# Value projections of 128 tokens by 512 weight columns, in groups of four units

**Profiler page.** One profiled execution on the slowest core, in us unless ns is written; L12 is line 12 of the kernel. 1 busy time (PEld: TensorE's weight loads), 2 busy tenths in 40 slices (PEclk: granted clock), 3 DMA queues, 4 the chain that ended last, 5 costly groups with the idle time before them and its releaser, 6 DMA issues.

```text
span 1847.5 us, 37822 instructions
## 1 busy us (share of the span) xinstructions
PE 1833.6 (99%) x15260; PEld 1580.0 (86%) x15260; DVE 1089.4 (59%) x1774; ACT 686.3 (37%) x1761; POOL 955.5 (52%) x758
## 2 busy tenths in 40 slices
PE   9999999999999999999999999999999999999999
PEld 7899988899998888888878888888888888888887
DVE  5444467433346465333457676786676887777673
ACT  4322233322233233333346556555555422222221
POOL 5767688766668888778735334333333121111110
PEclk9999999999999999999999999999999999999999
DMA  5555566644455554467658878798787650000000
GB/s 183 198 173 185 192 203 201 211 143 161 142 188 189 183 186 165 165 219 244 230 206 359 339 277 319 301 377 347 274 328 292 249 200 25 26 25 23 24 12 18
DMA packets 131293, 359.51 MB, mean 195 GB/s; under 512 B 12080, under 2 KB 53424, under 8 KB 120624
## 3 DMA queue, kind: packets, MB, share of 16 engines
q1 hardware_dynamic: 131120, 357.09, 53.9%
HBM read 229.11 MB, written 127.93 MB: 193 GB/s over the span
## 4 chain that ended last, share of the span: by engine, by line
PE 79%; DVE 2%; DMA 1%; ACT 1%; issue 1%; POOL 0%; DVEq 0%; SPq 0%; ACTq 0%
PE bank L1488 23%; PE bank L1490 22%; PE bank L1489 22%; PE bank L1589 3%; PE bank L1553 3%; PE bank L1569 2%; PE bank L1702 1%; PE bank L1679 1%; DMA x_tile<-in_x 1%; ACT scores L891 0%; PE bank L1658 0%; DMA ln_x<-in_x 0%; DVE attn_sum L1296 0%; DVE attn_t_lo L1268 0%; POOL wv_s_lo L751 0%
## 5 line engine op out<-in xcount | busy, mean ns | idle before, releaser
L1488 PE MATMUL bank<-tokens_hi,wkq_hi 128*128 128x512 f32 x888 | 346.8, 391 | 1.5 <-DVE tokens_lo L1063 0.8
L1489 PE MATMUL bank<-tokens_lo,wkq_hi 128*128 128x512 f32 x888 | 345.7, 389 | 0.0
L1490 PE MATMUL bank<-tokens_hi,wkq_lo 128*128 128x512 f32 x888 | 345.5, 389 | 0.0
L751 POOL TENSOR_TENSOR wkq_lo<-raw_wkq,wkq_hi 128x768 fp32r<-128x768 f32 x126 | 278.6, 2232 | 122.3 <-ACT wkq_hi L856 122.3
L1488 PE MATMUL bank<-wv_s_hi,tokens_hi 128*128 128x256 f32 x896 | 253.8, 283 | 1.5 <-POOL wv_s_lo L751 1.5
L1490 PE MATMUL bank<-wv_s_hi,tokens_lo 128*128 128x256 f32 x896 | 253.6, 283 | 0.0
L1489 PE MATMUL bank<-wv_s_lo,tokens_hi 128*128 128x256 f32 x896 | 253.6, 283 | 0.0
L1488 PE MATMUL bank<-wo_hi,attn_t_hi 128*128 128x512 f32 x512 | 205.7, 402 | 1.2 <-DVE attn_t_lo L1268 1.2
L1488 PEld LDWEIGHTS bank<-tokens_hi,wkq_hi 128*128 128x128 f32 x888 | 166.7, 188 | 39.3 <-DVE c L1113 3.0
L1490 PE MATMUL bank<-wo_hi,attn_t_lo 128*128 128x512 f32 x512 | 199.8, 390 | 0.0
L1489 PE MATMUL bank<-wo_lo,attn_t_hi 128*128 128x512 f32 x512 | 199.3, 389 | 0.0
(11 more groups left out here) (148 smaller groups left out, 3688.4 us busy)
## 6 DMA issues: line engine op xcount, KB each, us to landing
k_t<-c SPq DMA_DIRECT2D x128, 256.0 KB, 2.4
v_by_token<-c SPq DMA_DIRECT2D x128, 256.0 KB, 2.3
q_t<-c SPq DMA_DIRECT2D x128, 256.0 KB, 2.3
kt<-k_t SPq DMA_DIRECT2D x16, 2048.0 KB, 9.7
qt<-q_t SPq DMA_DIRECT2D x16, 2048.0 KB, 14.2
v<-v_by_token SPq DMA_DIRECT2D x16, 2048.0 KB, 12.8
raw_wkq<-in_wk SPq DMA_DIRECT2D x32, 512.0 KB, 4.1
raw_wv<-in_wv SPq DMA_DIRECT2D x16, 1024.0 KB, 5.4
```

The lines of the kernel that those rows point to most:

```text
L751: pool.tensor_tensor(lo, job_raw(r)[:, a:b, :], hi.bitcast(F32), ALU.subtract)\
L1488: pe.matmul(o, a[0], b[0], start=first_mm, stop=False, skip_group_check=not grouped)
L1489: pe.matmul(o, a[0], b[1], start=False, stop=False, skip_group_check=not grouped)
L1490: return pe.matmul(o, a[1], b[0], start=False, stop=last_mm, skip_group_check=not grouped)
```

**Timings so far.**

| what | value |
|---|---|
| median of 3 runs (lowest to highest) | 1851.08 us (1849.33 to 1852.5) |
| the profiled execution's own time | 1849.7 us |
| its span in the profile | 1847.5 us |
| TensorE busy | 1833.6 us (99%) |
| VectorE, ScalarE, GpSimd busy | 1089.4, 686.3, 955.5 us |
| granted TensorE clock | 1.0 |

**Reference program.**

```python
x = 32 x 64 tokens, D = 512; ctx = 32 x 64 context tokens; H = 32 heads of DH = 128
q = layernorm(x) @ Wq      # 512 -> 4096
k = ctx @ Wk
v = ctx @ Wv               # <- the change acts here
probs = softmax(where(mask, q k^T / sqrt(DH) + bias, -inf))
x = x + tanh(g0) * ((probs v) @ Wo)
x = x + tanh(g1) * sparse_ffn(layernorm(x))
```

**Patch.** A value unit is now 128 tokens by 512 weight columns. Its weights are those of two loads; four units (a quad) use the same weights, and the 16 value units of a half are four quads with two key units between them. There is one buffer of value weights in each half instead of two of half its size. The value sums of GpSimd are spread over the units ahead of the quad, those of the first quad of the second half two units further ahead; VectorE, which made two of the 16 sets of sums, makes none. The low parts of the value weights move from GpSimd to VectorE: the first of a pair stands behind u3, the second behind c21, in the unit before the quad (part 1) and in the one before that (part 0; one earlier still for the very first quad). The raw tokens get two buffers and are split in fewer units, and a value store writes 512 consecutive columns per token. The diff, cut to its core:

```diff
-UNITS = ([("k", 0, u) for u in range(6)] + [("v", 0, u) for u in range(16)] +
-         [("k", 0, u) for u in range(6, 16)] + [("k", 1, u) for u in range(4)] +
...
+QUAD = 4
+
+
+def with_quads(half, first):
+
+
+    out, u = [("k", half, k) for k in range(first)], first
+    for quad in range(4):
+        out += [("v", half, QUAD * quad + t) for t in range(QUAD)]
+        more = 2 if quad < 3 else 16 - u
+        out += [("k", half, k) for k in range(u, u + more)]
+        u += more
+    return out
...
+UNITS = (with_quads(0, 5) + with_quads(1, 4) +
          [("q", 0, u) for u in range(16)] + [("q", 1, u) for u in range(16)])
 NU = len(UNITS)
...
-V_UNITS = [n for n, u in enumerate(UNITS) if u[0] == "v" and u[2] % 2 == 0]
+V_UNITS = [n for n, u in enumerate(UNITS) if u[0] == "v" and u[2] % QUAD == 0 for _ in range(2)]
+V_END = [max(n for n, u in enumerate(UNITS) if u[:2] == ("v", half)) + 1 for half in range(2)]
...
+def job_at(r):
+
+
+    f, is_v, i = JOBS[r]
+    if not is_v:
+        if f < 5:
+            return (1, 2, 3, 3) if f == 4 else (0, 0, 1, 1)
+        if any(UNITS[f - k][0] == "v" for k in (1, 2)):
+            return f - 4, f - 4, f - 3, f - 3
+        return f - 2, f - 2, f - 1, f - 1
+    if i < 2:
+        return -1, f - 3 + i, f - 3, f - 1
+    if i in (8, 9):
+        return f - 7 + 2 * (i - 8), f - 6 + 2 * (i - 8), f - 2, f - 1
+    return f - 5, f - 4 + i % 2, f - 2, f - 1
+
+
+BY_POOL = sorted(range(2, len(JOBS)), key=lambda r: (job_at(r)[1], r))
+V_EARLY = [(r, 0) for r in V_JOB[2:]]
+HI_ORDER = [(0, 0), (1, 0), (0, 1), (1, 1)] + sorted(
+    ((r, part) for r in range(2, len(JOBS)) for part in range(2)), key=lambda q: (job_at(q[0])[2 + q[1]], q not in V_EARLY, q))
+LO_DVE = [(r, part) for r, part in HI_ORDER if r in V_JOB]
+LO_POOL = [q for q in HI_ORDER if q not in LO_DVE]
...
-SET_FROM = {1: 22, 2: 52, 3: 64}
-SET_FREE = {1: 22, 2: 52, 3: 64}
+SET_FREE = {1: V_END[0], 2: V_END[1], 3: 64}
+SET_FROM = {1: V_END[0], 2: V_END[1], 3: 66}
+TOKEN_LEAD = 4
+HI_STEPS = (((0, 0), (0, 1)), ((0, 2), (1, 0)), ((1, 1), (1, 2)))
+LO_STEPS = {(0, 1): (0, 0), (1, 0): (0, 1), (1, 1): (0, 2), (2, 0): (1, 0), (2, 1): (1, 1), (3, 0): (1, 2)}
...
-        vw = [[[at(f"wv_s{i}{j}_{n}", [P, 7, 2, 256], F32R, kb + 28 * j + 14 * k)
-                for k, n in enumerate(("hi", "lo"))] for j in range(2)] for i, kb in enumerate((60, 4))]
+        vw = [[at(f"wv_s{i}_{n}", [P, 7, 2, 512], F32R, kb + 28 * k) for k, n in enumerate(("hi", "lo"))]
+              for i, kb in enumerate((60, 4))]
...
-        kraw = [at(f"raw_wkq{i}", [P, 8, 256], F32, 160 + 8 * i) for i in range(2)]
+        kraw = [at(f"raw_wkq{i}", [P, 8, 256], F32, 206 + 8 * i) for i in range(2)]
...
-        def job_dest_free(r):
+        def job_dest_free(r, part):
             f, is_v, i = JOBS[r]
             if not is_v:
                 return (pe_p[3], KQ_UNITS[i - 2] + 1) if i >= 2 else None
             if i % 8 >= 2:
-                return pe_p[3], V_UNITS[i - 2] + 2
+                return pe_p[3 if part else 4], V_UNITS[i - 2] + QUAD
             return (pe_p[3], 32) if i >= 8 else (dve_xlo, 6)
...
                 if is_v:
-                    if i in (0, 8):
-                        sp.wait_ge(dve_xlo, 6 * (1 + i // 8))
-                    sp.dma_start(vraw[i % 2][:, 0:4, :], wv[u // 2].rearrange("p (a b) -> p a b", a=4))\
+                    if i in (8, 9):
+                        sp.wait_ge(dve_xlo, 9 + 3 * (i - 8))
+                    sp.dma_start(vraw[i % 2][:, 0:4, :], wv[i % 8].rearrange("p (a b) -> p a b", a=4))\
                         .then_inc(vraw_in[i % 2], 16)
...
                 if kind == "v":
-                    t = 4 * j + 2 * (u % 2)
-                    dst = v_d[half * G + u // 2, :, t:t + 2, i, :]
-                    sp.dma_start(dst, o[:, :].rearrange("q (t e) -> q t e", t=2)).then_inc(o_out[c][n % 2], 16)
+                    dst = v_d[half * G + 2 * (u // QUAD) + i, :, 4 * j + u % QUAD, :]
+                    sp.dma_start(dst, o[:, :]).then_inc(o_out[c][n % 2], 16)
...
+                    for part in range(2):
+                        if job_at(r)[2 + part] == n and (r, part) in LO_POOL:
+                            lo_part(r, part)
...
-                for r in range(2, len(JOBS)):
-                    if job_at(r)[0] == n and r not in BY_DVE:
+                for r in BY_POOL:
+                    if job_at(r)[1] == n:
                         sums(r)
...
-                act.activation(hi, job_raw(r)[:, a:b, :], ACT.Copy).then_inc(act_whi, 1)
+                if job_dest_free(r, part) and (r in V_JOB or not part):
+                    act.wait_ge(*job_dest_free(r, part))
+                act.activation(hi, job_raw(r)[:, a:b, :].rearrange("p a (c w) -> p a c w", c=2), ACT.Copy)\
+                    .then_inc(act_whi, 1)
...
             for n in range(NU):
+                for r in V_JOB:
+                    if job_at(r)[2] == n and JOBS[r][2] >= 2:
+                        hi_part(r, 0)
                 if n >= 2:
...
                 for r in range(2, len(JOBS)):
-                    _, a, b = job_at(r)
-                    if a == n:
-                        hi_part(r, 0)
-                    if b == n:
-                        hi_part(r, 1)
+                    for part in range(2):
+                        if job_at(r)[2 + part] == n and not (r in V_JOB[2:] and part == 0):
+                            hi_part(r, part)
...
+            def weight_lo(r, part):
+                dve.wait_ge(*hi_part_done(r, part))
+                a, b = ((1, 4), (4, 8))[part]
+                hi, lo = (t[:, a - 1:b - 1, :, :] for t in job_dest(r))
+                dve.tensor_tensor(lo, job_raw(r)[:, a:b, :].rearrange("p a (c w) -> p a c w", c=2),
+                                  hi.bitcast(F32), ALU.subtract).then_inc(dve_wlo, 1)
...
-                for q in BY_DVE:
-                    if job_at(q)[0] == n - 1:
-                        weight_sums(q)
...
                     ln_transpose(t)
+                for r, part in LO_DVE:
+                    if job_at(r)[2 + part] == n and JOBS[r][2] % 2 == 0:
+                        weight_lo(r, part)
...
                 sum_c21(n)
+                for r, part in LO_DVE:
+                    if job_at(r)[2 + part] == n and JOBS[r][2] % 2:
+                        weight_lo(r, part)
...
-                job = JOB_OF[n] if n in JOB_OF else JOB_OF[n - 1]
+                if kind == "v":
+                    half_jobs = V_JOB[8 * half + 2 * (u // QUAD):8 * half + 2 * (u // QUAD) + 2]
+                    parts_of = half_jobs if u % QUAD == 0 else []
+                else:
+                    parts_of = [KQ_JOB[n]]
...
+                    for r in parts_of:
+                        pe.wait_ge(*lo_part_done(r, 0))
...
+                    for r in parts_of:
+                        pe.wait_ge(*lo_part_done(r, 1))
...
                 if kind == "v":
-                    for t in range(2):
-                        cols = slice((2 * (u % 2) + t) * P, (2 * (u % 2) + t + 1) * P)
-                        for c in range(2):
-                            mm = three(o[:, t * 256:(t + 1) * 256], hi_lo(tokens, full, XI[m], c, cols),
-                                       hi_lo(weights, full, WI[m], c, full),
-                                       first_of_bank and t == 0 and c == 0, c == 1, False)
+                    cols = slice(u % QUAD * P, (u % QUAD + 1) * P)
+                    for c in range(2):
+                        mm = three(o[:, :], hi_lo(tokens, full, XI[m], c, cols), hi_lo(weights, full, WI[m], c, full),
+                                   first_of_bank and c == 0, c == 1, False)
```

More of the change, by code:

```diff
@@ L35 @@
 KQ_UNITS = [n for n, u in enumerate(UNITS) if u[0] != "v"]
-V_UNITS = [n for n, u in enumerate(UNITS) if u[0] == "v" and u[2] % 2 == 0]
+V_UNITS = [n for n, u in enumerate(UNITS) if u[0] == "v" and u[2] % QUAD == 0 for _ in range(2)]
+V_END = [max(n for n, u in enumerate(UNITS) if u[:2] == ("v", half)) + 1 for half in range(2)]
 JOBS = sorted([(n, False, i) for i, n in enumerate(KQ_UNITS)] + [(n, True, i) for i, n in enumerate(V_UNITS)])
-JOB_OF = {f: r for r, (f, _, _) in enumerate(JOBS)}
-BY_DVE = [JOB_OF[V_UNITS[0]], JOB_OF[V_UNITS[8]]]
+KQ_JOB = {f: r for r, (f, is_v, _) in enumerate(JOBS) if not is_v}
+V_JOB = [r for r, (_, is_v, _) in enumerate(JOBS) if is_v]
+def job_at(r):
[17 more added lines that the diff above has]
+LO_POOL = [q for q in HI_ORDER if q not in LO_DVE]
 XI = {1: 0, 2: 1, 3: 2, 4: 6, 5: 3, 6: 4, 7: 5}
@@ L144, in build @@
     with ExitStack() as whole:
-        arena_kb = 207
+        arena_kb = 222
         base = (nc.sbuf_base + 31) // 32 * 32
@@ L188, in build @@
               for i, kb in enumerate((4, 60))]
-        vw = [[[at(f"wv_s{i}{j}_{n}", [P, 7, 2, 256], F32R, kb + 28 * j + 14 * k)
-                for k, n in enumerate(("hi", "lo"))] for j in range(2)] for i, kb in enumerate((60, 4))]
```

(117 more changed lines are left out.)

25 lines of the change are left out of this document (9 added, 16 removed).

**Forecast.** TensorE, streaming matmuls without a gap, was taken to bound the projections. From 1851.1 us, 17.9 came off for the pace and 5 were added for waits, giving 1838 us, range 1831 to 1845.

**After the run.** The kernel now needs 0.52% less time.

The changed kernel takes 1841.12 us (median of 4 runs, 1840.69 to 1842.1) against 1850.96 us before (4 runs): 9.84 us less, a ratio of 0.9948, 95% interval 0.993 to 0.9965. The forecast was 1838 us, 1831 to 1845. The profiled executions took 1849.7 us before and 1842.1 us after.

What follows compares the result with a forecast made beforehand.

Steps and rivals of the forecast that it cites:

- the 5 us of the forecast: Added waits in the projections: 5 us in the sum, with 4 to 6 us estimated for eight quads.
- the pace: Value units on TensorE: each goes from 10.08 to 9.52 us at the key pace, 17.9 us less over 32 units.
- Eight quads wait for the last low part: Before product 6, each quad waits 0.5 to 0.8 us for VectorE's second low part, eight quads 4 to 6 us.
- GpSimd's value sums: Two sums per weight set, 5.2 us, fit with half a microsecond spare; perhaps a few tenths lost near second half's first quad.
- The token changes stay about as they were: Token work in the projections: claimed about unchanged, with no size given.
- The way to the other side: Late low parts and high parts chain, each of eight quads loses over 3 us: 1857 us; chance of slower 0.05.

**Why the prediction was right, and where its sum was off.**

The main cause is the width of the matmul. A value unit of 84 matmuls of 256 columns, which start 0.120 us apart, became one of 42 matmuls of 512 columns, which start 0.2267 us apart. With only the width put back, 256 columns in the otherwise changed kernel, the time went from 1841.12 to 1858.91 us: the columns are worth 17.8 us. The kernel gained 9.84 us, since the other parts of the change gave the rest back in waits of TensorE. These waits came to 10.0 us more than before, twice the 5 us of the forecast; the time fell inside the forecast's range because the pace was right and the range left 7 us on either side.

- **The pace: 17.9 us forecast, 17.8 measured.** Twice the columns take not twice the 120.0 ns but 226.7, 13.3 ns less: that much of a matmul with its weight load does not depend on the width, and 32 x 42 = 1344 fewer of them save 17.9 us. The Trainium skill (TensorE: Matmul & The Clock Gate, section Back-to-back issue gap) gives N/2.4 + 2.5 ns for the distance of starts of a matmul by itself; by that the saving would be an estimated 3.4 us. For a stream of weight loads and matmuls the same section has about 131 ns at 512 columns. The rows differ from both, and the measurement decides: 120.0 and 226.7 ns here, not 109 and 216, nor 131.
- **Eight quads wait for the last low part, which VectorE makes behind c21, 4 to 6 us forecast: 4.7 us measured** (0.86 us once, 0.55 us seven times). With both low parts of a pair made behind u3, TensorE had no wait for them at all, but waited for c22 instead, 0.6 us in each of six quads; the kernel took 1845.88 us in its one run. So it was VectorE's order, as forecast.
- **GpSimd's value sums, forecast to fit into the units with half a microsecond to spare and a few tenths lost: the mis-sized term.** The key units lost 4.9 us, 3.6 of them ahead of the second half's first quad. The forecast had 5.2 us for a set of value sums, which is right (four operations of 1299 ns, not two as it says). But in the unit ahead of a hole GpSimd has the weights of a key unit to make as well: 3.0 us of key sums, 5.4 of value sums and 4.2 of key low parts are 12.6 us against a unit of 9.5. In place of half a microsecond to spare there are 3.1 us too many, and the trace shows holes of 1.94 and 1.66 us there. With the sums placed ahead of no key low part the idle time of this kind fell from 4.0 to 0.3 us (what is left is the hole at 34 us, whose cause is open); the total stayed at 1841.52 us because the first quad's sums then came late, with a hole of 3 us and five microseconds at a granted clock of 0.50 behind it. The lead of two units, which the forecast gave no price, is worth 4.85 us: without it the kernel took 1845.97 us.
- **"The token changes stay about as they were": off by 2.4 us.** Waits for VectorE's block sums rose from 2.6 to 5.0 us. In the changed kernel two token low parts stood together between u3 and c22 for 4.83 us while GpSimd was at work, and a layer-norm step took 2.62 us where it takes 0.54 alone. Both stand in the kernel before too, but shorter: 4.10 us with a hole of 0.24 us in place of 1.05, and 2.07 us with a hole of 1.07 in place of 1.34. That their length is the cause is read from the timelines; no run took them apart.
- **The way to the other side** was 1857 us, by late parts that chain. It did not come, but it is near: with all value low parts on GpSimd the kernel takes 1858.93 us, with only the last of each quad there 1865.88. In this order of the work the wide unit thus pays only with the value low parts on VectorE; an order made for GpSimd was not tried.

In sum, the forecast was 17.9 - 5 = 13 us. The traces give 17.9 gained and 14.6 us of waits in place of 4.6, 7.9 us net; the timed medians give 9.84, with an interval of about 6.5 to 13 us.

**What to carry to other kernels.**

When TensorE is the limit and its stream has no holes, price a reshaping by the distance of starts at both widths, read in stretches of the same kernel: a fixed cost per matmul shows there. Then look for the give-back in the engines that prepare operands, one unit at a time, with all that an engine has to do in that unit: a job that is small on average makes a hole if it stands in one piece ahead of something that TensorE wants next. And before two engines share a preparation, see whether they can run at the same time at all: one low part in four, given to an idle engine, cost 25 us here, part of it by a lower granted clock.

**What the runs showed of the hardware.**

- With the last low part of each quad on GpSimd, a VectorE operation that reads and writes SBUF stood still while GpSimd had one running: 6.34 us in place of 2.28, beside a GpSimd operation of 4.60 us that had started 0.41 us earlier. With all value low parts on GpSimd, a block sum of VectorE with one operand in PSUM took its 0.69 us beside them. The Trainium skill (SBUF — State Buffer, section Who interferes with whom) says that a VectorE instruction with two SBUF inputs contends with a GpSimd instruction that reads SBUF, and that the later one blocks until the first is done. The trace agrees: 120.88 us, the end of GpSimd's operation, plus 2.15 us is the end of VectorE's, 123.03 us.
- Waits of TensorE of 3.0 us (value sums of the first quad late) and 5.5 us idle (value sums without their lead) were followed by stretches at a granted clock of 0.50 and 0.54 (0.50 is the 1.2 GHz level); waits of up to 1.71 us idle in the changed kernel left it at 1.00. The length of the wait alone does not settle it: with the last low part of each quad on GpSimd the clock fell behind three of seven waits of 2.20 us, and with all value low parts there it stayed at 1.00 behind one of 3.14 us.
- A wait costs TensorE more than the idle time beside it: 10.0 us idle in sixteen waits were 13.9 us by the distance of starts, 0.24 us more for each. The first matmul behind a wait takes 0.47 to 0.50 us in place of 0.39.
